# Expert selection for all tokens at once ahead of the chunk loop, and a bf16 broadcast of the weights

## What was changed

The gate and the selection move out of the chunk loop. They run once for all chunks (in the order 1, 2, 3, 0, so that `x1f` holds chunk 0 at the end) in tiles that share their memory with the expert weights `ew`. The selection instructions work on `nsub` = 32 values per partition. The loop transposes chunks 1 to 3 again. `wFrow` and the moved row are bf16, as are the ones. In the first stage the semaphore of the transposes is split in two.

```diff
-    X0T = Sem(nc, "X0T", dma=True)
+    X0T = [Sem(nc, f"X0T{i}", dma=True) for i in range(2)]
...
-                X0T.wait(sy)
+                X0T[s].wait(sy, b._x0t.get(s, 0))
...
+        nsub = S // 128
+        wFrow = p3.enter_context(nc.sbuf_tensor("wFrow", [E, S], BF16))
...
+        for tcg in list(range(1, n_tc)) + [0]:
+            tg0 = tcg * TC
...
+            TN.wait(sy)
+            sy.dma_start_transpose(
+                bass.AP(x1f.ap().tensor, 0,
+                        [[x1f.ap().ap[0][0], 128], [TC, di_n], [1, TC]]),
+                x1b_h[tg0:tg0 + TC, :]).then_inc(XF.h, 16)
...
+        def sl_e(tens, e, n=E):
+            return _ap2(tens, e, [[n, nsub]])
...
+        for jj in range(nsub):
...
+            b.V(lambda jj=jj, co=co: vc.tensor_copy(
+                wFrow[:, jj * 128:(jj + 1) * 128], psC[0:E, co:co + 128]))
...
+        pg.close()
+        EWCOL = max(hc_n * I, ic_n * D)
+        ew = [[p3.enter_context(nc.sbuf_tensor(f"ew{s}{m}", [128, EWCOL], BF16))
+               for m in range(3)] for s in range(2)]
...
+            VC.wait(sy, wfrow_done)
...
+            if tc > 0:
+                X1W[0].wait(sy)
+                X1W[1].wait(sy)
+                X1B[0].wait(sy)
+                X1B[1].wait(sy)
+                TN.wait(sy, b._prev_aval)
+                XF.wait(sy)
+                sy.dma_start_transpose(
...
-                sy.dma_start(wrowF1[0:1, :], wFrow[e:e + 1, :]).then_inc(WR.h, 16)
+                sy.dma_start(wrowB1[0:1, :],
+                             wFrow[e:e + 1, t0:t0 + TC]).then_inc(WR.h, 16)
...
                     TN.inc(tn.matmul(psC[0:128, m * 512:m * 512 + w],
-                                     ones1[0:1, :],
-                                     wrowF1[0:1, m * 512:m * 512 + w],
+                                     ones1b[0:1, :],
+                                     wrowB1[0:1, m * 512:m * 512 + w],
                                      start=True, stop=True))
```

More of the change, by code:

```diff
@@ L168, in build_program @@
     ones1 = nc.alloc_sbuf_tensor("ones1", [1, 128], F32)
+    ones1b = nc.alloc_sbuf_tensor("ones1b", [1, 128], BF16)
     attn_scope = ExitStack()
@@ L221, in build_program @@
     b.V(lambda: vc.memset(ones1[0:1, :], 1.0))
+    b.V(lambda: vc.memset(ones1b[0:1, :], 1.0))
     VC.wait(gp)
@@ L311, in build_program @@
                 X0[s].wait(vc)
-                X0T.wait(vc, b._x0t.get(s, 0))
+                X0T[s].wait(vc, b._x0t.get(s, 0))
                 b.V(lambda s=s: vc.tensor_copy(x0c[s][:, :], x0b[s][:, 0:D]))
@@ L321, in build_program @@
                             [[x0f[xsl].ap().ap[0][0], 128], [TCW, di_n], [1, 128]]),
[L322 to L325, removed]
+                    x0c[s][:, :]).then_inc(X0T[s].h, 16)
+                X0T[s].n += 16
+                b._x0t[s] = X0T[s].n
+            x0f_dma = (X0T[0].n, X0T[1].n)
             xsl = tc % 2
@@ L332, in build_program @@
                 VC.wait(tn, wqkv_ready)
-                X0T.wait(tn, x0f_dma)
+                X0T[0].wait(tn, x0f_dma[0])
+                X0T[1].wait(tn, x0f_dma[1])
                 for di in range(di_n):
@@ L684, in build_program @@
         wgstage = p3.enter_context(nc.sbuf_tensor("wgstage", [128, di_n * E], F32))
[L685 to L696, removed]
+        nsub = S // 128
+        wFrow = p3.enter_context(nc.sbuf_tensor("wFrow", [E, S], BF16))
         wrowB1 = p3.enter_context(nc.sbuf_tensor("wrowB1", [1, TC], BF16))
-        EWCOL = max(hc_n * I, ic_n * D)
-        ew = [[p3.enter_context(nc.sbuf_tensor(f"ew{s}{m}", [128, EWCOL], BF16))
-               for m in range(3)] for s in range(2)]
         lnt38 = p3.enter_context(nc.sbuf_tensor("lnt38", [128, 128], F32))
+        pg = ExitStack()
+        _g = pg.enter_context
+        sfc_f = _g(nc.sbuf_tensor("sfc_f", [E, TC], F32))
+        st_t = _g(nc.sbuf_tensor("st_t", [128, nsub * E], F32))
+        gsum = _g(nc.sbuf_tensor("gsum", [128, nsub * 4], F32))
+        cntg = _g(nc.sbuf_tensor("cntg", [128, nsub * 4], F32))
+        selg = _g(nc.sbuf_tensor("selg", [128, nsub * 4], F32))
+        tmpe = _g(nc.sbuf_tensor("tmpe", [128, nsub * E], F32))
+        cnte = _g(nc.sbuf_tensor("cnte", [128, nsub * E], F32))
+        wraw = _g(nc.sbuf_tensor("wraw", [128, nsub * E], F32))
+        scr8 = _g(nc.sbuf_tensor("scr8", [128, nsub * E], F32))
+        den = _g(nc.sbuf_tensor("den", [128, nsub], F32))
         sy.dma_start(wgstage.ap().rearrange("p (c e) -> p c e", c=di_n),
@@ L708, in build_program @@
         wgate_ready = VC.n
+        pslot_free = {}
+        b._gate_sc = 0
+        for tcg in list(range(1, n_tc)) + [0]:
[8 more added lines that the diff above has]
+                x1b_h[tg0:tg0 + TC, :]).then_inc(XF.h, 16)
+            XF.n += 16
+            b._xf_val = XF.n
+            XF.wait(tn, b._xf_val)
+            VC.wait(tn, wgate_ready)
+            SC.wait(tn)
+            for di in range(di_n):
+                for m in range((TC + 511) // 512):
+                    w = min(512, TC - m * 512)
+                    ins = tn.matmul(psA[0:E, m * 512:m * 512 + w],
+                                    wgateB[:, di * E:(di + 1) * E],
+                                    x1f[:, di * TC + m * 512: di * TC + m * 512 + w],
+                                    start=(di == 0), stop=(di == di_n - 1))
+            TN.inc(ins)
+            TN.wait(sc)
+            b.S(lambda: sc.activation(sfc_f[:, :], psA[0:E, 0:TC], AF.Sigmoid))
+            b._gate_sc = SC.n
+            SC.wait(vc)
+            LD.wait(vc)
+            b.V(lambda: vc.tensor_scalar_add(sfc_f[:, :], sfc_f[:, :], bgate8[:, 0:1]))
+            sfc_ready = VC.n
+            for j in range(tsub_n):
+                jj = tcg * tsub_n + j
+                sl = jj % 4
+                co = sl * 512
+                VC.wait(tn, max(pslot_free.get(sl, 0), sfc_ready))
+                TN.inc(tn.transpose(psC[0:128, co:co + E],
+                                    sfc_f[:, j * 128:(j + 1) * 128],
+                                    ident[0:E, 0:E]))
+                TN.wait(vc)
+                b.V(lambda jj=jj, co=co: vc.tensor_copy(
+                    st_t[:, jj * E:(jj + 1) * E], psC[:, co:co + E]))
+                pslot_free[sl] = VC.n
@@ new lines, in sl_e @@
+        def sl_e(tens, e, n=E):
+            return _ap2(tens, e, [[n, nsub]])
+        for g4 in range(4):
+            b.V(lambda g4=g4: vc.tensor_tensor(sl_e(gsum, g4, 4),
+                                               sl_e(st_t, 2 * g4),
+                                               sl_e(st_t, 2 * g4 + 1), ALU.add))
+        for g4 in range(4):
+            others = [x for x in range(4) if x != g4]
+            b.V(lambda g4=g4, o=others[0]: vc.tensor_tensor(
+                sl_e(cntg, g4, 4), sl_e(gsum, o, 4), sl_e(gsum, g4, 4), ALU.is_gt))
+            for o in others[1:]:
+                b.V(lambda g4=g4, o=o: vc.tensor_tensor(
+                    sl_e(selg, g4, 4), sl_e(gsum, o, 4), sl_e(gsum, g4, 4), ALU.is_gt))
+                b.V(lambda g4=g4: vc.tensor_tensor(
+                    sl_e(cntg, g4, 4), sl_e(cntg, g4, 4), sl_e(selg, g4, 4), ALU.add))
@@ new lines, in build_program @@
+        for g4 in range(4):
+            b.V(lambda g4=g4: vc.tensor_single_scalar(
+                sl_e(selg, g4, 4), sl_e(cntg, g4, 4), 2.0, ALU.is_lt))
+        for e in range(E):
+            b.V(lambda e=e: vc.tensor_tensor(
+                sl_e(tmpe, e), sl_e(st_t, e), sl_e(selg, e // 2, 4), ALU.mult))
+        for e in range(E):
+            others = [x for x in range(E) if x != e]
+            b.V(lambda e=e, o=others[0]: vc.tensor_tensor(
+                sl_e(cnte, e), sl_e(tmpe, o), sl_e(tmpe, e), ALU.is_gt))
+            for o in others[1:]:
+                b.V(lambda e=e, o=o: vc.tensor_tensor(
+                    sl_e(scr8, e), sl_e(tmpe, o), sl_e(tmpe, e), ALU.is_gt))
+                b.V(lambda e=e: vc.tensor_tensor(
+                    sl_e(cnte, e), sl_e(cnte, e), sl_e(scr8, e), ALU.add))
@@ new lines, in build_program @@
+        for e in range(E):
+            b.V(lambda e=e: vc.tensor_single_scalar(
+                sl_e(scr8, e), sl_e(cnte, e), 2.0, ALU.is_lt))
+            b.V(lambda e=e: vc.tensor_single_scalar(
+                sl_e(cnte, e), sl_e(tmpe, e), 0.0, ALU.is_gt))
+            b.V(lambda e=e: vc.tensor_tensor(
+                sl_e(scr8, e), sl_e(scr8, e), sl_e(cnte, e), ALU.mult))
+            b.V(lambda e=e: vc.tensor_tensor(
+                sl_e(wraw, e), sl_e(scr8, e), sl_e(st_t, e), ALU.mult))
@@ new lines, in build_program @@
+        den_ap = _ap2(den, 0, [[1, nsub]])
+        b.V(lambda: vc.tensor_tensor(den_ap, sl_e(wraw, 0), sl_e(wraw, 1), ALU.add))
+        for e in range(2, E):
+            b.V(lambda e=e: vc.tensor_tensor(den_ap, den_ap, sl_e(wraw, e), ALU.add))
+        b.V(lambda: vc.tensor_scalar_add(den_ap, den_ap, 1e-20))
+        b.V(lambda: vc.reciprocal(den_ap, den_ap))
```

(49 more changed lines are left out.)

## What the kernel has to compute

```python
logits = xf @ gate_w                       # 8 experts
sfc = sigmoid(logits) + gate_bias
group_scores = top_k(sfc.reshape(T, 4, 2), 2)[0].sum(-1)
# keep the best 2 of 4 groups, of these the best 2 experts
topk_w = topk_w / (topk_w.sum(-1) + 1e-20) * 2.5
g = silu(einsum('th,ehi->tei', xf, w_gate)); u = einsum('th,ehi->tei', xf, w_up)
experts_y = einsum('tei,eih->teh', g * u, w_down)
# y = weighted sum of the chosen experts; + silu(x @ sw_gate) * (x @ sw_up) @ sw_down
```

## Where the time went without the edit

| what | value |
|---|---|
| median of 2 timed runs | 6172.33 us (6139.27 to 6205.39) |
| the profiled execution | 6000.84 us, span 5999.7 us on its slowest core |
| PE, DVE, ACT busy | 4106.1, 2149.0, 2462.6 us |
| chain that ended last: PE, DVE, DMA | 31%, 5%, 3% of the span |
| VectorE, `wb<-psC`, 128x1024 f32 (L988) | 1.225 us each, 32 times |
| VectorE, `scr<-tmpe`, 128x8 f32 (L834) | 0.175 us each, 192 times |

### Its profile

How to read it: one execution, slowest core, us unless ns; L and a number is a source line. 1 busy time by engine, 2 the same in 40 slices (tenths; PEclk the granted TensorE clock), 3 DMA queues, 4 the chain that set the end, 5 groups by cost and what they waited for, 6 DMA issues and landing times. The chain is left out here.

```text
span 5999.7 us, 82095 instructions; the slowest of 8 cores (5979.5 to 5999.7 us)
## 1 busy us (share of the span) xinstructions
PE 4106.1 (68%) x29572; PEld 2503.2 (42%) x29572; DVE 2149.0 (36%) x3064; ACT 2462.6 (41%) x2363; POOL 125.7 (2%) x125
## 2 busy tenths in 40 slices
PE   2546666666666666666666627994599549964997
PEld 0212222222222222222222205883388428862886
DVE  2011243243333334233243343443344334443444
ACT  0114867867687676876867800000000000000000
POOL 0000101001010000000000000000000000000000
PEclk9768988988898888988989957996699769986998
DMA  2222414224040100001010040214012302120121
GB/s 77 53 63 71 130 33 132 66 81 123 8 137 15 36 1 28 8 1 36 1 36 1 1 140 22 82 68 133 13 74 85 125 10 79 70 102 25 64 85 50
DMA packets 163908, 354.65 MB, mean 59 GB/s; under 512 B 79425, under 2 KB 79425, under 8 KB 147010
## 3 DMA queue, kind: packets, MB, share of 16 engines
q1 hardware_dynamic: 163522, 349.39, 17.9%
HBM read 259.04 MB, written 73.40 MB: 55 GB/s over the span
## 5 line engine op out<-in xcount | busy, mean ns | idle before, releaser
L575 ACT ACTIVATE pb<-psS,consts 128x1024 bf16<-128x1024 f32 x2048 | 2188.3, 1112 | 460.7 <-PE psC L563 409.9
L527 PE MATMUL psS<-QT,KTC 64*128 64x512 bf16 x2048 | 808.1, 395 | 567.5 <-ACT pb L575 558.6
L552 PE MATMUL psC<-pb,Vp 64*128 64x512 bf16 x2048 | 822.0, 401 | 329.5 <-DVE mrgS L502 329.0
L918 ACT ACTIVATE gs<-psS 128x1024 bf16<-128x1024 f32 x160 | 163.8, 1024 | 1672.1 <-PE psS L896 1672.1
L527 PEld LDWEIGHTS psS<-QT,KTC 64*128 64x128 bf16 x2048 | 192.7, 94 | 1558.1 <-issue 1558.1
L531 PE MATMUL psS<-QT,KTC 64*128 64x512 bf16 x2048 | 837.6, 410 | 0.0
L555 PE MATMUL psC<-pb,Vp 64*128 64x512 bf16 x2048 | 828.5, 405 | 0.0
L563 PE MATMUL psC<-pb,Vp 64*128 64x512 bf16 x2048 | 822.0, 401 | 0.0
L559 PE MATMUL psC<-pb,Vp 64*128 64x512 bf16 x2048 | 818.7, 400 | 0.0
L492 DVE COPY mrgP<-psC 64x512 f32<-64x512 f32 x64 | 43.7, 683 | 1730.0 <-PE psC L563 1730.0
L896 PE MATMUL psS<-x1f,ew 128*128 128x256 bf16 x5120 | 599.0, 276 | 20.1 <-DVE gu L930 19.2
(11 more groups left out here) (108 smaller groups left out, 2926.6 us busy)
## 6 DMA issues: line engine op xcount, KB each, us to landing
ew<-ewb SPq DMA_DIRECT2D x129, 1024.0 KB, 7.5
ewb<-ewcast SPq DMA_DIRECT2D x120, 256.0 KB, 3.3
x0b<-x SPq DMA_DIRECT2D x32, 512.0 KB, 3.9
cstage<-wg SPq DMA_DIRECT2D x32, 512.0 KB, 4.3
cstage<-wu SPq DMA_DIRECT2D x32, 512.0 KB, 4.5
cstage<-wd SPq DMA_DIRECT2D x32, 512.0 KB, 4.0
x0r<-x SPq DMA_DIRECT2D x32, 512.0 KB, 4.9
x1s<-x1t SPq DMA_DIRECT2D x32, 512.0 KB, 3.1
```

Of the source, the lines that this page charges most:

```text
L527: tn.matmul(psS[0:128, so:so + QC], KTC[kcS][0:64, ko:ko + 128], QT[pS][0:64, q0:q0 + QC], start=True, stop=True, tile_position=(0, 0))
L552: tn.matmul(psC[0:128, 0:QC], Vp[gE][0:64, vo:vo + 128], pb[slp][0:64, 0:QC], start=st, stop=sp, tile_position=(0, 0))
L575: SC.inc(sc.activation(pb[ke % 4][:, 0:2 * QC], psS[:, sl * 1024:sl * 1024 + 2 * QC], AF.Exp, bias=consts[:, CNC:CNC + 1]))
```

## A guess before measuring

The prediction took a serial chain between feed-forward chunks, with TensorE mostly idle, as the bound. 161 + 90 + 15 - 5 - 73 - 32 = 156 us off the median of 6172.33 gave 6015 us, range 5835 to 6070.

## Measured

New time over old: 0.9676, so faster.

The changed kernel is faster. Its median is 6006.78 us (5797.29 to 6187.42, 11 runs) against 6229.62 us of the kernel before (6001.44 to 6281.13, 10 runs, taken beside it). The ratio is 0.9676, with a 95% interval from 0.9603 to 0.9748: 3.2% less time. It leaves out, where the medians do not, the executions in which the cores of a die showed a lower granted TensorE clock (0.79 against 0.87 in the slowest of the changed kernel) and the time was some per cent longer. The profiled executions agree: a span of 5795.6 us against 5999.7 us, 204 us less.

The account below looks back on a forecast made before the run.

Parts of the forecast that it names:

- the page's chain: Between feed-forward chunks: serial transposing load, gate matmul, small VectorE instructions and row broadcast, TensorE mostly idle; not the matmuls' throughput.
- three passes saved: Selection, 53.7 us in one chunk, made once for four chunks: three of these go, 161 us less.
- 5 us more for the wide one: Remaining selection pass, 32 values per partition instead of 8: about 0.025 us more on each of some 190 instructions.
- the bf16 broadcast: Row broadcast: bf16 matmuls of 0.6 to 0.9 us replace 3.75 us; 2.9 us less, 32 times, about 90 us.
- the price of the extra transposes: Chunks 1 to 3 transposed twice, 24.3 us each from issue to gate matmul: 73 us added.
- The late weights: Before the first expert matmul, next chunk's load and first expert's weights: 28 us; with second expert's, some 32 us added.
- the 15 us gained at the first transpose: The 4 MB transfer that held up the first transpose for 16 us now comes after the selection: 15 us gained.
- The strongest case against it: 32-value selection instructions cost four times the 8-value ones: selection 215 us again, about 6185 us; no chance of its own.
- The split semaphore of the first stage: First stage: splitting the transposes' semaphore saves almost nothing, as VectorE waits for loads there.

## Review

### Why the prediction was right, and which term was off

The forecast was faster by over 2%, 156 us (2.6%), with a likeliest median of 6015 us. Measured were 204 us in the profile and a ratio of 0.9676, 3.2%; the median was 6006.78 us. Direction and mechanism held.

That the median came within 8 us of 6015 is luck. The forecast was taken off a median of 6172.33 us; the one measured beside the result was 6229.62 us, 57 us higher, and the two medians lie 223 us apart, not 156.

One reading of the prediction doesn't hold: that the page's chain shows the stretch between the chunks and not the matmuls. The chain's largest items are the expert matmuls of the loop (10, 9 and 9% of the span); no item of the transposes, the selection or the broadcast has more than 2%. That the stretch is serial stands in the timeline rows.

**The main cause is that the small selection instructions are made once on 32 values instead of four times on 8.** With four passes of 8 values put back, in the same place ahead of the loop, the kernel took 5951.0 us instead of 5795.6: 155 of the 204 us. One such instruction hardly grows with its width. The groups of one of them by line and form (xcount | busy us, mean ns), before and after:

```profile
L834 DVE TENSOR_TENSOR scr<-tmpe 128x8 f32<-128x8 f32 x192 | 33.6, 175 | 21.1 <-DVE cnte L836 1.0 <-DVE cnte L831 0.5
```

```profile
L784 DVE TENSOR_TENSOR scr<-tmpe 128x32 f32<-128x32 f32 x48 | 10.5, 218 | 5.0
```

Four times the values cost 25% more time, for a quarter of the instructions. The forecast had three passes saved (161 us) and 5 us more for the wide one; the wide pass took 62.0 instead of 53.7 us, 8 us more (43 ns on each of some 190 instructions). The Trainium skill, "VectorE: DVE Perf Modes", section on the TRN2 errata, says that operations on SBUF pay a fixed cost per instruction, so that small tiles pay it again each time; the 175 ns for 8 values and 218 ns for 32 agree.

**The second cause is the bf16 broadcast.** With f32 rows put back the kernel took 5890.0 us: 94 us more, where 90 were forecast. On six of the eight cores the feed-forward stage took 90 us more; on the other two, the slowest among them, the end of the last chunk ran at a lower granted clock (0.81 instead of 1.00). The row's repeat fell from 5.76 to 2.96 us, as expected from matmuls of 0.6 to 0.9 us (they took 0.90 to 1.01 in the rows of chunk 0) behind an unchanged wait of 2 us for the row's DMA. The Trainium skill, "FP8 and Floating Point Precision", TensorE Precision Notes, gives true FP32 four passes through the array; 3.75 us against 0.90 to 1.01 for the same columns agrees.

**The step that failed is the price of the extra transposes.** Chunks 1 to 3 are transposed twice, once for the gate ahead of the loop and again in it. The forecast took 24.3 us for each of the three, 73 us, from a transpose in the loop. There, 4 MB of the next chunk's load had been issued just ahead of it on the same queue; ahead of the loop nothing stands in front. The landing times of the four new transposes were 9.7 to 12.6 us, and the trace of before had the fast case too, in the last chunk, which loads no next one. That one transpose, in the timeline (start us, us in SyncE's queue), then all by their line (ns in the queue, min/median/max), before, and ahead of the loop after:

```profile
5391.29 8.77 SPq L768 DMA_TRANSPOSE x1f<-x1b  x1
```

```profile
L768 SPq DMA_TRANSPOSE x1f<-x1b x4: 8770/21378/21977, 3527.7 to 5391.3; - x4
...
DMA to landing us min/median/max: 10.9/23.4/24.1
```

```profile
L720 SPq DMA_TRANSPOSE x1f<-x1b x4: 7708/8102/10590, 3512.3 to 3577.2; - x4
...
DMA to landing us min/median/max: 9.7/10.1/12.6
```

Summed from these (the median of four is the mean of the middle two), all landings took 10.9 + 24.1 + 2 x 23.4 = 81.8 us before; after, 42.5 us ahead of the loop and 58.6 us in it (10.3 + 23.3 + 25.0), 101.1 us. The extra transposes cost 19 us, not 73. These 54 us are the main part of the gap. From each chunk's start up to its first row's DMA, all four together, the changed kernel took 125 us less, where the terms gave 66 (161 - 5 + 15 - 73 - 32). From there through the broadcast to the next weight load it took 82 us less, where 90 were forecast. That the load ahead makes the difference was shown by moving it behind the broadcast in chunks 1 and 2: their transposes came down from 23 to 25 us to 10 to 12 us and the span from 5795.6 to 5763.9 us.

**The late weights were sized right.** Their memory is shared with the selection's tiles, so the first expert's 3 MB are loaded only after the selection, behind 4 MB of the next chunk. TensorE waited 27.87 us for the first expert's weights; 28 were forecast, and 4 more for the first row, which didn't come (its DMA took the usual 2 us). With the 15 us gained at the first transpose the move of gate and selection out of the loop was forecast to cost 73 + 32 - 15 = 90 us. With the f32 rows and the four passes both put back, so that only the move was left, the stage took 37 us more than before; by the rows of the changed kernel 19 + 28 - 15 = 32 of these are accounted for, the other 5 are not.

**The strongest case against it, that a wide instruction costs as much as four narrow ones, fell** with 218 ns against 4 x 175. (By the prediction's own terms that case gives 6172 us, not 6185: 73 + 32 - 15 - 90 is nothing.) And a rival for the gain, that it comes from taking a serial stretch out of the loop, fell with the run in which only that move was left: it lost 37 us.

**The split semaphore of the first stage** brought nothing that can be seen, as forecast: in the profiled executions the feed-forward stage began at 3502 to 3514 us on the eight cores before and at 3500 to 3515 after. No run changed it alone.

### What to carry to other kernels

Where small instructions on a few values per partition form a serial chain, count the instructions, not the values: collect all tokens and make the chain once, even if inputs have to be brought in twice. Before pricing a DMA from a row of the trace, look at what had been issued ahead of it on its queue, and look for the one instance where nothing was. After work has moved to the front, see which load now ends last there.

### What the runs showed that was not expected

A transposing DMA of a 1024-token chunk occupied SyncE's queue for 8 to 11 us and landed in 10 to 13 when nothing stood ahead, and for 21 to 23 us, landing in 23 to 25, right behind a load of 4 MB (slowest cores of the kernels before and after). So the order of two DMAs in the loop, with no other edit, was worth 27 us of the stage. VectorE's instructions on 32 values took 218 ns, 43 ns more than on 8, 1.8 ns per added value, where the broadcast's copy of 1,024 contiguous values took 1.225 us, 1.2 ns each with its fixed part. The prediction had used that figure, so its 5 us for the wide pass became 8. The copy also reads one operand instead of two, and from PSUM; whether this or the step of 8 between the selection's values is the reason was not tried.
